# Graph-network kernel on 8 cores: the products of ones left out at the start, and the last two batches' ending in another order

## The chip, the cores and the metric

One Trainium2 chip has two dies of four cores; this kernel runs on all 8 cores. Each core has TensorE (PE, matrix products), VectorE (DVE), ScalarE (ACT), GpSimd (POOL) and SyncE (SP, which issues the transfers here). The metric is the device time in microseconds (us) of the slowest of the 8 cores. The cores exchange nothing: each computes 8 of the 64 graphs ("batches" here).

## The reference, cut to what matters

Per batch there are 128 nodes with 64 features, and a weight for each pair of nodes. An edge network runs on each of the 128 x 128 pairs, its result is summed over one side with the weights, and a node network with a layer norm follows.

```python
e_in = concatenate([innode, outnode])            # x of both ends of a pair
node2edge = relu(e_in @ W_e1 + b_e1)             # 128 wide
edge2edge = relu(node2edge @ W_e2 + b_e2)        # 128 wide, for 128 x 128 pairs
out = einsum('bij,bijh->bjh', adj, edge2edge)
out = relu(out @ W_n1 + b_n1)
out = relu(out @ W_n2 + b_n2)
out = concatenate([x, out]) @ W_out + b_out
x = layernorm(x + out)
```

## The kernel before

**The edge part** takes nearly all of the time. Since `e_in @ W_e1` splits into a term of each end, two small products per batch give v and u (128 x 128 each), and POOL adds them for all pairs (L327), two tiles at a time; ACT applies the relu in place (L365). A tile is 8 nodes j against all 128 nodes i, 1024 columns; a batch has 16 tiles, a core 128. PE multiplies each tile by `W_e2` in two halves of 512 columns (`z_half`, L624), each half as two float32 instructions, into a ring of three tiles of PSUM (`z_ps`). DVE takes a half as soon as it is there (`z_ready`), applies the bias and relu, multiplies by the weights `adj_wide` and sums over i (L518), then gives the space free (`z_free`). Three to four pairs of nodes per tile go in one DVE instruction; ACT then sums the first of each pair alone (L379), and POOL subtracts it from the pair's sum (L309, L339). SP brings the weights chunk by chunk.

**The start.** Nothing can be multiplied until `first_pack` (the weights of u and v and the first batch's x, 97.5 KB) has landed, the first transfer that SP issues. Until then PE runs `keep_busy(12)`: 12 products of a constant of ones in bfloat16, 128 x 256, whose result nobody reads (L694). Then `first_products` makes v and u twice (L575 to L578): early_v and early_u for DVE, first_v and first_u for ACT. DVE and ACT make the first four tiles' `y_ring` node by node (`first_y_of`, L487 and L348), without POOL. Tile 0 is multiplied in four pieces of 256 columns (L621), each as soon as its two nodes are there; tile 1 begins the 512-column form of L624.

**The end.** Batches 6 and 7 are groups 3 and 4 (`LAST - 1` and `LAST`). Batch 6 has layer 0 within the loop over batch 7; its layer 1 (L656), and its output product (L634 and L664, `node_product(LAST - 1, 2)`), come after the loop. Batch 7's node layers are split in columns: the first 112 nodes (`FIRST_OF_0`, `FIRST_OF_1`) can be done while DVE still works on the last two tiles, the last 16 nodes (`REST_OF_0`, `REST_OF_1`) only afterwards. Each layer 0 is two products that accumulate: the bias rows (L676) and the sum times `W_n1` (L679). Layer 1 is L684, batch 7's output product L689. ACT applies the relus (L416, L409). The norm of a batch: ACT squares and sums the output (L426) and takes the reciprocal root (L431); DVE computes `var4` (L530), `error` (L536), `rstd` (L541) and the output `y_out` (L553), and SP stores it (L274). DVE does all four steps of batch 6, then all four of batch 7.

**What sets the order.** Each engine runs its own list, written out by hand; semaphores count how far the others are. `layer_done` and `relu_done` give the place of each node product and relu in these counts.

Of the kernel before, what the change touches and what calls it, by code (L numbers as in the profile page):

```python
# [28 lines left out]
WARM = 12  # L29
# [16 lines left out]
def build_gnn(nc, x_ones, adj_t, adj_rows, adj_n, adj_first, pack, edge_pack, node_pack, out_pack, out):  # L46
# [12 lines left out]
    with ExitStack() as ctx:  # L59
        def sb(name, shape, dt=F32):  # L60
            return ctx.enter_context(nc.sbuf_tensor(name, shape, dt))
# [40 lines left out]
        rstd = sb("rstd", [N, 2])  # L102
# [3 lines left out]
        ones = nc.const_aps.tensor(1.0, [H, 2 * N], BF16)  # L106
# [48 lines left out]
        norm_step = sem("norm_step")  # L155
        stored = [sem(f"stored_{s}") for s in range(2)]
# [48 lines left out]
        def layer_done(g, layer):  # L205

            order = [(h, k) for h in range(LAST) for k in range(3)][:-1]
            order += [(LAST, FIRST_OF_0), (LAST, FIRST_OF_1), (LAST, REST_OF_0), (LAST - 1, 2), (LAST, REST_OF_1), (LAST, 2)]
            return order.index((g, layer)) + 1

# [36 lines left out]
        def _(sp):  # L247
# [23 lines left out]
            def store(g):  # L271
                first, size = GROUPS[g][0], len(GROUPS[g])
                sp.wait_ge(norm_step, NORM * (g + 1))
                sp.dma_start(out[first:first + size].rearrange("b n f -> n b f"), y_out[:, g % 2, 0:size, :]  # L274
                             ).then_inc(stored[g % 2], DMA)
# [66 lines left out]
        def _(act):  # L342
# [130 lines left out]
            roots(LAST)  # L473

        @block.vector
        def _(dve):
# [47 lines left out]
            def norm(g, step):  # L524
                size = len(GROUPS[g])
                total, root = total_of[:, g % 2], root_of(g)
# [5 lines left out]
                if step == 1:  # L532
                    dve.wait_ge(root_done, g + 1)
                    dve.wait_ge(norm_step, NORM * g + 1)
                    for k in range(size):
                        ins = nc.vector.scalar_tensor_tensor(  # L536
                            out=error[:, k:k + 1], in0=var4[:, k:k + 1], scalar=root[:, k:k + 1],
                            in1=root[:, k:k + 1], op0=ALU.mult, op1=ALU.mult)
                if step == 2:
                    dve.wait_ge(norm_step, NORM * g + 2)  # L540
                    ins = nc.vector.scalar_tensor_tensor(  # L541
                        out=rstd[:, 0:size], in0=error[:, 0:size], scalar=3.0, in1=root[:, 0:size],
                        op0=ALU.add, op1=ALU.mult)
                if step == 3:
                    dve.wait_ge(norm_step, NORM * g + 3)
# [20 lines left out]
            for g in (LAST - 1, LAST):  # L566
                for step in range(NORM):
                    norm(g, step)

        @block.tensor  # L570
        def _(pe):
# [101 lines left out]
            def last_layer_0(layer, some, tiles, pieces_set):  # L673
                if layer == REST_OF_0:
                    pe.wait_ge(z_free, freed(ALL - END, 1))
                nc.tensor.matmul(last_ps(layer), b_rows[:], adj_nat[:, B - 1, some], start=True, stop=False)  # L676
                pe.wait_ge(z_free, freed(tiles - 1, 1))
                pe.wait_ge(rest_set, pieces_set)
                nc.tensor.matmul(last_ps(layer), w_n1, agg[:, B - 1, some], start=False, stop=True  # L679
                                 ).then_inc(node_mm, 1)  # L680
# [11 lines left out]
            def keep_busy(times):  # L692
                for _ in range(times):
                    nc.tensor.matmul(rows(z_ps[:, 0, 0:2, :]), ones[:, 0:H], ones, start=True, stop=True)  # L694

            keep_busy(WARM)
# [17 lines left out]
            last_out_x()  # L714
            last_layer_0(FIRST_OF_0, most, ALL - END, B)
            last_layer_1(FIRST_OF_1, most, FIRST_OF_0)
            last_layer_0(REST_OF_0, rest_of, ALL, B + 1)
# [52 lines left out]
```

## Time and profile before

| | |
|---|---|
| time, median of 3 runs | 274.61 us (274.37 to 274.85) |
| the profiled execution, its own time | 274.72 us |
| its slowest core (core 1), first to last instruction | 272.9 us |
| the other cores | 272.4 to 272.8 us |
| outside the span | 1.8 us |
| mean granted TensorE clock by core | 0.881 to 0.886 |
| busy on core 1: PE, DVE, ACT, POOL | 267.8, 247.8, 239.8, 226.3 us |

Times in the rows are us from the start of the span of the core concerned. PE is the engine's products and PEld the loading of its weights, which runs ahead of them. A float32 product shows as two instructions. The granted clock (PEclk) is a share of 2.4 GHz: 1.00 is 2.4 GHz, 0.50 is 1.2 GHz. Before the first clock record of a core the view shows 1.00 whatever the clock is; there the spacing of the products tells it.

### The profile page before, as it was taken

How to read it: one execution, taken by the hardware profiler on the slowest of the kernel's cores; microseconds unless marked ns; L12 is line 12 of the kernel's file. 1: busy time of each engine (PE TensorE's matmuls, PEld its weight loads, DVE VectorE, ACT ScalarE, POOL GpSimd, SP SyncE). 2: the span in 40 equal slices, each digit the busy share in tenths (PEclk: the TensorE clock that was granted, in tenths of full speed). 3: DMA queues.
4: the chain of work that ended last, by engine and by line, in shares of the span. 5: the costliest groups of instructions: out<-in, count | busy, mean ns of one | idle time of the engine just before them, and what ended most of it. 6: DMA issues, size and time to landing. Idle time of an engine off the chain costs nothing.

```text
span 272.9 us, 3914 instructions; the slowest of 8 cores (272.4 to 272.9 us)
## 1 busy us (share of the span) xinstructions
PE 267.8 (98%) x624; PEld 125.3 (46%) x624; DVE 247.8 (91%) x1311; ACT 239.8 (88%) x920; POOL 226.3 (83%) x79
## 2 busy tenths in 40 slices
PE   8999999999999999999999999999999999999993
PEld 7444444444444445444444444444444444544452
DVE  4998999899799887988999979899999999999993
ACT  4999998788889877997989888799999999999994
POOL 3999999989698778796988969889999999999000
PEclk9988888888888888888888888999999999999997
DMA  5999999999999999999886675879999985000000
GB/s 132 303 296 361 341 327 341 345 330 324 342 322 359 322 300 298 324 310 331 274 319 226 251 288 177 270 237 294 299 288 295 306 305 219 0 11 1 0 2 10
DMA packets 12763, 68.78 MB, mean 252 GB/s; under 512 B 2427, under 2 KB 3778, under 8 KB 5314
## 3 DMA queue, kind: packets, MB, share of 16 engines
q1 hardware_dynamic: 12738, 68.53, 75.9%
q14 instruction: 20, 0.16, 0.3%
q8 instruction: 5, 0.08, 0.1%
HBM read 68.26 MB, written 0.26 MB: 251 GB/s over the span
## 4 chain that ended last, share of the span: by engine, by line
PE 97%; DVE 2%; ACT 1%; issue 0%; DVEq 0%; ACTq 0%
PE z_ps L624 89%; PE node_bank L591 1%; PE z_ps L694 1%; PE z_ps L621 1%; DVE prod L518 1%; PE node_bank L652 1%; PE node_bank L648 1%; PE node_bank L664 1%; PE node_bank L634 1%; PE node_bank L656 1%; DVE z_ps L518 0%; ACT prod L379 0%; PE node_bank L577 0%; DVE y_out L553 0%; PE act_bank L684 0%
## 5 line engine op out<-in xcount | busy, mean ns | idle before, releaser
L624 PE MATMUL z_ps<-y_ring,edge_sb 128*128 128x512 f32 x506 | 248.4, 655 | 0.0
L327 POOL TENSOR_TENSOR y_ring<-vu 128x2048 f32<-128x2048 f32 x56 | 201.2, 3608 | 22.4 <-PE z_ps L624 22.3
L518 DVE SCALAR_TENSOR_TENSOR prod<-z_ps,neg_b_e,adj_wide 128x256 f32<-128x256 f32 x392 | 173.8, 483 | 17.0 <-PE z_ps L624 8.1
L624 PEld LDWEIGHTS z_ps<-y_ring,edge_sb 128*128 128x128 f32 x506 | 105.3, 209 | 131.7 <-issue 107.9
L379 ACT ACTIVATE prod<-prod 128x128 f32<-128x128 f32 x392 | 109.7, 343 | 20.9 <-DVE z_ps L518 16.6
L365 ACT ACTIVATE y_ring<-y_ring 128x2048 f32<-128x2048 f32 x62 | 119.4, 1925 | 0.9 <-POOL y_ring L327 0.6
L379 ACT ACTIVATION_READ_ACCUMULATOR prod<-prod 128x1 f32 x392 | 75.3, 202 | 0.0
L518 DVE SCALAR_TENSOR_TENSOR z_ps<-z_ps,neg_b_e,adj_wide 128x128 f32<-128x128 f32 x240 | 75.2, 356 | 0.0
L518 DVE DVE_READ_ACCUMULATOR z_ps<-z_ps,neg_b_e,adj_wide 128x1 f32 x240 | 34.5, 144 | 0.0
L518 DVE DVE_READ_ACCUMULATOR prod<-z_ps,neg_b_e,adj_wide 128x1 f32 x392 | 33.4, 85 | 0.0
L327 POOL TENSOR_TENSOR y_ring<-first_vu 128x2048 f32<-128x2048 f32 x6 | 21.4, 3611 | 3.8 <-ACT first_vu L437 3.8
L309 POOL TENSOR_TENSOR agg<-agg 128x48 f32<-128x48 f32 (+2 forms) x9 | 2.3, 260 | 13.0 <-ACT agg L385 13.0
L348 ACT ACTIVATE y_ring<-first_vu 128x128 f32<-128x128 f32 x16 | 4.8, 389 | 0.0
L426 ACT ACTIVATE squares<-node_bank 128x64 f32<-128x64 f32 x7 | 1.5, 220 | 3.6 <-PE node_bank L664 3.6
L591 PEld LDWEIGHTS node_bank<-x_sb,first_pack 128*128 128x128 f32 x16 | 3.3, 214 | 2.5 <-issue 2.3
L591 PE MATMUL node_bank<-x_sb,first_pack 128*128 128x256 f32 (+1 forms) x16 | 4.3, 396 | 0.0
L487 DVE TENSOR_SCALAR y_ring<-act_bank 128x128 f32<-128x128 f32 x6 | 1.7, 348 | 2.8 <-PE act_bank L576 2.8
L409 ACT ACTIVATE node<-node_bank,node_sb 128x256 f32<-128x256 f32 (+1 forms) x8 | 3.9, 482 | 0.0
L694 PE MATMUL z_ps<-const-bfloat16-1.0 128*128 128x256 bf16 x12 | 2.7, 417 | 0.8 <-PEq L763 0.8
L634 PEld LDWEIGHTS node_bank<-out_sb,x_sb 128*128 128x128 f32 x14 | 2.5, 200 | 1.6 <-issue 1.6
L664 PE MATMUL node_bank<-node_sb,node 128*128 128x64 f32 x14 | 2.8, 284 | 0.0
L530 DVE TENSOR_SCALAR var<-total 128x1 f32<-128x1 f32 x8 | 0.9, 146 | 2.0 <-ACT squares L426 2.0
(83 smaller groups left out, 58.5 us busy)
## 6 DMA issues: line engine op xcount, KB each, us to landing
adj_wide<-adj_t SPq DMA_DIRECT2D x40, 1024.0 KB, 7.3
adj_wide<-adj_rows SPq DMA_DIRECT2D x18, 1024.0 KB, 27.1
adj_wide<-adj_first SPq DMA_DIRECT2D x12, 512.0 KB, 12.9
adj_nat<-adj_n SPq DMA_DIRECT2D x3, 128.0 KB, 18.9
x_sb<-x_ones SPq DMA_DIRECT2D x3, 65.0 KB
out<-y_out SPq DMA_DIRECT2D x3, 64.0 KB, 5.9
node_sb<-node_pack SPq DMA_DIRECT2D x1, 161.0 KB, 23.6
adj_nat<-adj_n SPq DMA_DIRECT2D x2, 64.0 KB, 7.5
```

The costliest lines, as they stand in the source:

```text
L327: nc.gpsimd.tensor_tensor(y, each_v, each_u, ALU.add).then_inc(y_sum, 1)
L348: ins = nc.scalar.activation(first_y_of(j), first_vu[:, 0, :], ACT.Relu, bias=first_vu[:, 1, j:j + 1])
L365: nc.scalar.activation(slot, slot, ACT.Relu).then_inc(y_ready, 1)
L379: ins = nc.scalar.activation(p, p, ACT.Copy, accum_out=to)
L409: nc.scalar.activation(dst[:, 0:cols], node_ps(g)[:, 0:cols], ACT.Relu, bias=bias).then_inc(node_act, 1)
L518: ins = nc.vector.scalar_tensor_tensor(out=prod[:, tile % P_RING, n:last + 1, :] if paired(tile, n) else e, in0=e, scalar=neg_b_e2[:], in1 ...
L591: ins = nc.tensor.matmul(node_bank[:, side * 2 * N:(side * 2 + hi - lo) * N], w, flat(x_sb[:, lo:hi]), start=True, stop=True)
L621: ins = nc.tensor.matmul(rows(z[:, n:n + 2]), w_e2, rows(y[:, n:n + 2]), start=True, stop=True)
L624: nc.tensor.matmul(rows(z), w_e2, rows(y), start=True, stop=True).then_inc(z_ready, 1)
L634: nc.tensor.matmul(dev_ps(g)[:, k * F:(k + 1) * F], x_sb[:, b, :], w_out_x, start=True, stop=False)
L664: mm = nc.tensor.matmul(dev_ps(g)[:, k * F:(k + 1) * F], node2[:, k * N:(k + 1) * N], w_out_h, start=False, stop=True)
L694: nc.tensor.matmul(rows(z_ps[:, 0, 0:2, :]), ones[:, 0:H], ones, start=True, stop=True)
```

## The change

Three edits. The constant `WARM`, `ones` and `keep_busy` go, so PE's first instruction is the first product that needs `first_pack`. On PE, the last 16 nodes' layer 0 (`REST_OF_0`), bias rows and product, is put ahead of layer 1 of the first 112 nodes (`FIRST_OF_1`); the bias rows have a function of their own. And batch 6's last step, output times `rstd`, goes from DVE to ACT, at the end of ACT's list; `rstd` gets a buffer per group, a semaphore `six_normed` tells SP, and `normed` counts DVE's steps less one for batch 7.

```diff
...
-WARM = 12
...
-        ones = nc.const_aps.tensor(1.0, [H, 2 * N], BF16)
...
-            order += [(LAST, FIRST_OF_0), (LAST, FIRST_OF_1), (LAST, REST_OF_0), (LAST - 1, 2), (LAST, REST_OF_1), (LAST, 2)]
+            order += [(LAST, FIRST_OF_0), (LAST, REST_OF_0), (LAST, FIRST_OF_1), (LAST - 1, 2), (LAST, REST_OF_1), (LAST, 2)]
             return order.index((g, layer)) + 1
+
+        def normed(g, steps):
+
+            return NORM * g + steps - (g == LAST)
...
-                sp.wait_ge(norm_step, NORM * (g + 1))
+                if g == LAST - 1:
+                    sp.wait_ge(six_normed, 1)
+                else:
+                    sp.wait_ge(norm_step, normed(g, NORM))
...
             roots(LAST)
+            act.wait_ge(norm_step, normed(LAST - 1, NORM - 1))
+            act.wait_ge(stored[(LAST - 1) % 2], DMA * ((LAST - 1) // 2))
+            rstd = rstd_of[:, (LAST - 1) % 2]
+            nc.scalar.activation(y_out[:, (LAST - 1) % 2, 0, :], dev_ps(LAST - 1)[:, 0:F], ACT.Copy, scale=rstd[:, 0:1]
+                                 ).then_inc(six_normed, 1)
...
-            for g in (LAST - 1, LAST):
-                for step in range(NORM):
-                    norm(g, step)
+            for step in range(NORM - 1):
+                norm(LAST - 1, step)
+            for step in range(NORM):
+                norm(LAST, step)
...
-            def last_layer_0(layer, some, tiles, pieces_set):
+            def last_bias_rows(layer, some):
                 if layer == REST_OF_0:
                     pe.wait_ge(z_free, freed(ALL - END, 1))
                 nc.tensor.matmul(last_ps(layer), b_rows[:], adj_nat[:, B - 1, some], start=True, stop=False)
+
+            def last_layer_0(layer, some, tiles, pieces_set):
                 pe.wait_ge(z_free, freed(tiles - 1, 1))
...
-            def keep_busy(times):
-                for _ in range(times):
-                    nc.tensor.matmul(rows(z_ps[:, 0, 0:2, :]), ones[:, 0:H], ones, start=True, stop=True)
-
-            keep_busy(WARM)
             first_products()
...
             last_out_x()
+            last_bias_rows(FIRST_OF_0, most)
             last_layer_0(FIRST_OF_0, most, ALL - END, B)
+            last_bias_rows(REST_OF_0, rest_of)
+            last_layer_0(REST_OF_0, rest_of, ALL, B + 1)
             last_layer_1(FIRST_OF_1, most, FIRST_OF_0)
-            last_layer_0(REST_OF_0, rest_of, ALL, B + 1)
             node_product(LAST - 1, 2)
```

PE at its start, before the change. `act_bank`, `node_bank` and `z_ps` are banks of PSUM; the bare words in brackets are the semaphores waited for.

```order
1 L694 MATMUL z_ps<-const-bfloat16-1.0 128x256 x12
2 L575 MATMUL act_bank<-first_pack 128x128 [waits pack_blank_set,first_pack_in]
3 L576 MATMUL act_bank<-first_pack 128x6
4 L577 MATMUL node_bank<-first_pack 128x128
5 L578 MATMUL z_ps<-first_pack 128x128
6 L621 MATMUL z_ps<-y_ring,edge_sb 128x256 [waits first_y_dve,edge_pack_in]
```

The same place after the change.

```order
1 L587 MATMUL act_bank<-first_pack 128x128 [waits pack_blank_set,first_pack_in]
2 L588 MATMUL act_bank<-first_pack 128x6
3 L589 MATMUL node_bank<-first_pack 128x128
4 L590 MATMUL z_ps<-first_pack 128x128
5 L633 MATMUL z_ps<-y_ring,edge_sb 128x256 [waits first_y_dve,edge_pack_in]
```

Nothing stands ahead of the first product of `first_pack` any more; what follows is the same.

PE after the last edge product, before the change. The 112 and the 16 are the nodes of batch 7; the forms with 64 columns are the output products.

```order
184 L676 MATMUL act_bank<-adj_nat,b_rows 128x112 [waits first_saved_of,adj_nat_in_4]
185 L679 MATMUL act_bank<-agg,node_sb 128x112 [waits rest_set,z_free]
186 L684 MATMUL act_bank<-node,node_sb 128x112 [waits node_act]
187 L676 MATMUL z_ps<-adj_nat,b_rows 128x16 [waits z_free]
188 L679 MATMUL z_ps<-agg,node_sb 128x16 [waits rest_set,z_free]
189 L634 MATMUL node_bank<-out_sb,x_sb 128x64 [waits node_act]
190 L664 MATMUL node_bank<-node_sb,node 128x64
191 L684 MATMUL z_ps<-node,node_sb 128x16 [waits node_act]
192 L689 MATMUL z_ps<-node_sb,node 128x64 [waits node_act]
```

After the change:

```order
183 L688 MATMUL act_bank<-adj_nat,b_rows 128x112 [waits first_saved_of,adj_nat_in_4]
184 L693 MATMUL act_bank<-agg,node_sb 128x112 [waits rest_set,z_free]
185 L688 MATMUL z_ps<-adj_nat,b_rows 128x16 [waits z_free]
186 L693 MATMUL z_ps<-agg,node_sb 128x16 [waits rest_set,z_free]
187 L698 MATMUL act_bank<-node,node_sb 128x112 [waits node_act]
188 L646 MATMUL node_bank<-out_sb,x_sb 128x64 [waits node_act]
189 L676 MATMUL node_bank<-node_sb,node 128x64
190 L698 MATMUL z_ps<-node,node_sb 128x16 [waits node_act]
191 L703 MATMUL z_ps<-node_sb,node 128x64 [waits node_act]
```

The 16 nodes' layer 0 is now ahead of the 112 nodes' layer 1, which stands behind its wait for DVE's last half.

DVE after its last edge instruction, before the change:

```order
259 L530 TENSOR_SCALAR var<-total 128x1
260 L536 SCALAR_TENSOR_TENSOR error<-var,node_bank 128x1
261 L541 SCALAR_TENSOR_TENSOR rstd<-error,node_bank 128x1
262 L553 TENSOR_SCALAR y_out<-node_bank,rstd 128x64
263 L530 TENSOR_SCALAR var<-total 128x1
264 L536 SCALAR_TENSOR_TENSOR error<-var,z_ps 128x1
265 L541 SCALAR_TENSOR_TENSOR rstd<-error,z_ps 128x1
266 L553 TENSOR_SCALAR y_out<-z_ps,rstd 128x64
```

And the end of ACT's list after the change:

```order
171 L432 ACTIVATE squares,total<-z_ps 128x64
172 L437 ACTIVATE z_ps<-total,four_eps 128x1
173 L483 ACTIVATE y_out<-node_bank,rstd 128x64
```

DVE's first `y_out` is gone from between batch 6's `rstd` and batch 7's `var`, and stands as ACT's last instruction, behind batch 7's root.

## Rows read from the trace of the kernel before

**Rows 1.** The page: the chain that ended last, shares of the span.

```profile
PE 97%; DVE 2%; ACT 1%; issue 0%; DVEq 0%; ACTq 0%
```

**Rows 2.** Timeline, PE of core 1: start us, us, instruction, idle before.

```profile
0.79 2.72 PE L694 MATMUL z_ps<-const-bfloat16-1.0 128*128 128x256 bf16 x12 [0.79 <-PEq L763]
3.30 0.64 PE L575 MATMUL act_bank<-first_pack 128*128 128x128 f32 x2
...
5.01 2.58 PE L621 MATMUL z_ps<-y_ring,edge_sb 128*128 128x256 f32 x8
7.42 3.18 PE L624 MATMUL z_ps<-y_ring,edge_sb 128*128 128x512 f32 x7
```

**Rows 3.** The same of core 7.

```profile
3.69 0.28 PE L576 MATMUL act_bank<-first_pack 128*128 128x6 f32 x2
...
4.78 2.09 PE L621 MATMUL z_ps<-y_ring,edge_sb 128*128 128x256 f32 x8 [0.25 <-DVE y_ring L487]
6.71 3.60 PE L624 MATMUL z_ps<-y_ring,edge_sb 128*128 128x512 f32 x8
```

**Rows 4.** By line, L624 on core 1: ns min/median/max, first and last start.

```profile
L624 PE MATMUL z_ps<-y_ring,edge_sb x25: 698/698/701, 29.3 to 41.9; 128*128 128x512 f32 x25
...
L624 PE MATMUL z_ps<-y_ring,edge_sb x29: 592/592/592, 199.7 to 211.7; 128*128 128x512 f32 x29
```

**Rows 5.** Windows, core 1: busy by engine (PE, PEld, DVE, ACT, POOL), PEclk, DMA, GB/s.

```profile
10.00:11.00 1.00, 1.00 (x4) 0.46 (x3) 1.00 (x7) 1.00 (x3) 1.00 (x1) 0.89 0.99 336
11.00:12.00 1.00, 1.00 (x3) 0.40 (x2) 1.00 (x7) 1.00 (x1) 1.00 (x1) 0.81 0.90 348
...
173.00:174.00 1.00, 1.00 (x4) 0.48 (x3) 0.99 (x5) 0.73 (x3) 1.00 (x1) 0.93 1.16 314
```

**Rows 6.** Spans and clocks of cores 1 and 7.

```profile
core 1: 272.9 us, clock 0.881
...
core 7: 272.4 us, clock 0.882
```

**Rows 7.** DMA landings, core 1: of the issues in the first 8 us, and of the stores.

```profile
edge_sb<-edge_pack SPq DMA_DIRECT2D x1, 64.5 KB, 2.1
...
DMA to landing us min/median/max: 1.5/1.7/7.2
```

**Rows 8.** Who waited for whom, core 2, first 10 us: total, times, longest.

```profile
PEld act_bank L575 <- DMA first_pack<-pack: 0.3, 1, 0.3
```

**Rows 9.** Timeline of the start, core 1: SP's first issue and weight load of L575.

```profile
0.75 0.43 SPq L277 DMA_DIRECT2D first_pack<-pack  x1
...
3.09 0.55 PEld L575 LDWEIGHTS act_bank<-first_pack 128*128 128x128 f32 x2
```

**Rows 10.** Timeline of the end, core 1, from DVE's last edge instruction.

```profile
266.92 0.14 DVE L518 DVE_READ_ACCUMULATOR z_ps<-z_ps,neg_b_e,adj_wide 128x1 f32 x1
...
267.15 0.30 PEld L676 LDWEIGHTS z_ps<-adj_nat,b_rows 128*128 128x128 f32 x2
...
267.38 0.30 PEld L679 LDWEIGHTS z_ps<-agg,node_sb 128*128 128x128 f32 x2
...
267.82 0.28 ACT L416 ACTIVATE node<-z_ps,node_sb 128x16 f32<-128x16 f32 x1 [0.67 <-PE z_ps L679]
...
268.14 0.30 PEld L684 LDWEIGHTS z_ps<-node,node_sb 128*128 128x128 f32 x2
...
268.58 0.28 ACT L416 ACTIVATE node<-z_ps,node_sb 128x16 f32<-128x16 f32 x1 [0.24 <-PE z_ps L684]
...
269.81 0.27 ACT L431 ACTIVATE z_ps<-total,four_eps 128x1 f32<-128x1 f32 x1
269.84 0.28 DVE L553 TENSOR_SCALAR y_out<-node_bank,rstd 128x64 f32<-128x64 f32 x1
270.04 0.14 DVE L530 TENSOR_SCALAR var<-total 128x1 f32<-128x1 f32 x1
270.15 1.24 SPq L274 DMA_DIRECT2D out<-y_out  x2
270.30 0.22 DVE L536 SCALAR_TENSOR_TENSOR error<-var,z_ps 128x1 f32<-128x1 f32 x1
```

More of the change, by code:

```diff
@@ L101, in build_gnn @@
         error = sb("error", [N, 2])
-        rstd = sb("rstd", [N, 2])
+        rstd_of = sb("rstd", [N, 2, 2])
         four_eps = sb("four_eps", [N, 1])
@@ L155, in build_gnn @@
         norm_step = sem("norm_step")
+        six_normed = sem("six_normed")
         stored = [sem(f"stored_{s}") for s in range(2)]
@@ L525, in norm @@
                 size = len(GROUPS[g])
-                total, root = total_of[:, g % 2], root_of(g)
+                total, root, rstd = total_of[:, g % 2], root_of(g), rstd_of[:, g % 2]
                 if step == 0:
@@ L533, in norm @@
                     dve.wait_ge(root_done, g + 1)
-                    dve.wait_ge(norm_step, NORM * g + 1)
+                    dve.wait_ge(norm_step, normed(g, 1))
                     for k in range(size):
@@ L539, in norm @@
                 if step == 2:
-                    dve.wait_ge(norm_step, NORM * g + 2)
+                    dve.wait_ge(norm_step, normed(g, 2))
                     ins = nc.vector.scalar_tensor_tensor(
@@ L544, in norm @@
                 if step == 3:
-                    dve.wait_ge(norm_step, NORM * g + 3)
+                    dve.wait_ge(norm_step, normed(g, 3))
                     if g >= 2:
```

## The prediction

> **What bounds the kernel now.** I read the chain that ended last first: PE is 97% of it [rows 1]. Then the spacing of the edge products by line: at a granted clock of 0.81 a float32 instruction of 512 columns starts every (41.9 - 29.3) / 24 = 0.525 us, at 1.00 every (211.7 - 199.7) / 28 = 0.43 us [rows 4], and both are back to back: PE never waits for DVE, ACT or POOL over 20 and more instructions. So whatever delays the edge products at the start moves the whole stream, and the end with it. The windows give the stages: full clock until about 10.4 us, 0.81 until about 173.4 us, then 1.00 to the end [rows 5].
>
> The start needs more care, because the view has no clock record there. The 12 products of ones take (3.30 - 0.79) / 12 = 0.21 us each for 256 columns [rows 2]. At a column per clock that is 1.2 GHz: PE starts the kernel at half clock. Where it rises can be read from tile 0, eight instructions of 256 columns (L621). On core 1 they take 7.42 - 5.01 = 2.41 us [rows 2]; with 0.43 us each at 1.2 GHz and 0.215 us at 2.4 GHz, 3.2 of the eight were slow, so the clock rose at about 5.01 + 3.2 x 0.43 = 6.4 us. On core 7 the same eight start at 4.78 and end at 6.71, some waits for DVE's nodes among them, and already the small products after 3.69 us are fast [rows 3]: there the clock rose at about 3.6 us. Counted from PE's first product at 0.79, the rise came 2.8 to 5.6 us later, by core. And it shows in the end: core 7 has a span of 272.4 us, core 1, the latest riser and slowest core, 272.9 [rows 6].
>
> **The ones, first term.** What is removed lies ahead of everything and computes nothing. Two things change.
>
> First, PE can start on `first_pack` when that lands, not at 3.09 [rows 9]. When it lands no row says for core 1. SP issues it at 0.75 [rows 9]; the next transfer, two thirds its size, needed 2.1 us from issue to landing [rows 7], which gives 2.85. Bounds: on core 2 PE waited 0.3 us for it after the ones, so it landed about 3.3 there [rows 8]; on the early side the shortest landing of a transfer of this kernel, 1.5 us for a store of 32 KB [rows 7], gives 2.25. I take 2.85, so products, v, u and tile 0 start 0.24 us sooner: tile 0 at 4.77 in place of 5.01. The chain there is PE's own (the four small products), so it does follow; the DVE and ACT nodes start sooner with it.
>
> Second, the clock. If it rises after PE has been at work for as long as before, the lag of 2.8 to 5.6 us now counts from 2.85 and not from 0.79. The rise comes 2.06 us later on each core, on core 1 at 6.4 + 2.06 = 8.46. While the clock is at half, tile 0 and its followers gain half a microsecond of full-clock work per microsecond. The stream behaves as if it had started, at full clock, at the middle between its start and the rise: before at (5.01 + 6.4) / 2 = 5.70, after at (4.77 + 8.46) / 2 = 6.61. That is **0.91 us later**, all on PE's chain. Nothing covers it: DVE takes its first tile when it has made its own nodes, and PE, which must be only just ahead then, stays the later of the two from there on. At 0.81 the lag is a longer time (1.1 us) but the same number of columns, and at the end it is 0.91 us again. Bounds: landing at 2.25 gives 0.31 us, at 3.3 (no sooner start, rise 2.5 us later) 1.25 us.
>
> Here the Trainium skill bears on the choice. Its page "TensorE: Matmul & The Clock Gate", Part 1, says that half clock is the default state and that sustained matmul activity releases it; the rows agree, 0.21 us per product of ones at first and 0.43 us for 512 float32 columns later. By that rule dropping the ones speaks against the change, and by the 0.91 us above. The same page says that a peak-current limit takes a die to 13/16 once three of its cores run dense products, that all-ones operands don't trip it, and that it holds while the load lasts. The trace agrees on the share (0.81) and not on the last point: it ended at about 173.4 with the products running on. By the rule on ones the limit's start at 10.4 us would stay where it is, as the edge stream starts at nearly the same time.
>
> **The 16 nodes' layer 0 ahead, second term.** DVE's last instruction ends at 266.92 + 0.14 = 267.06 [rows 10]. Before, PE then still had the 112 nodes' layer 1 and the bias rows in hand, and loaded the weights of the 16 nodes' sum at 267.38. Now it waits with both bias rows done and loads at 267.06 + 0.04 = 267.10 (0.04 us is the handover from ACT's relu, 267.82 + 0.28, to PE's load at 268.14). The relu of these 16 follows 0.44 us after the load, as before (267.38 to 267.82), so at 267.54, done at 267.82. Behind the wait stand the 112 nodes' layer 1, batch 6's two output products and the 16 nodes' layer 1; loads follow one another every 0.23 us (267.15 to 267.38), so the last of them loads at 267.10 + 4 x 0.23 = 268.02. It was 268.14, when it waited for ACT. The layer 1 of the 112 that is now held up by DVE's last half starts 0.4 us later (267.33) and its relu ends by about 268.2, ahead of the 16 nodes' last relu at 268.46: that covers it. So PE's cadence becomes the bound and **0.12 us** is gained. Bounds: nothing, if the handover or cadence is slower by 0.03 us per product; 0.28, if loads follow without a gap.
>
> **Batch 6's last step by ACT, third term.** DVE's y_out of batch 6 starts at 269.84 and keeps `var` of batch 7 until 270.04, `error` until 270.30 [rows 10]. ACT had the root of batch 7 done at 269.81 + 0.27 = 270.08. Without y_out, `var` goes at about 269.84 and `error` starts with the root, at 270.11: **0.19 us** sooner, and batch 7's rstd, y_out and store with it. What ACT takes over starts behind its root at 270.08, some 0.28 us (its relus of 16 columns take that), and ends at 270.36; nothing stands behind it on ACT. SP issues batch 6's store then, at 270.39 instead of 270.15, and batch 7's store stands behind it. An issue takes about 270.15 + 1.24 - 271.06 = 0.33 us, so SP is free at 270.72, and batch 7's y_out comes at 270.84: covered, with 0.1 us to spare. If ACT's step took 0.4 us, store 7 would wait and the gain would fall to about 0.1. Bounds 0.05 and 0.25.
>
> **Sum.** +0.91 - 0.12 - 0.19 = +0.60 us on the profiled execution, 274.72 to 275.32. The median of the runs lies 0.11 below that execution, so I forecast 274.61 + 0.60 = **275.2 us**. A measurement of this kernel can tell about 0.2% (0.55 us) from no change, so the forecast sits just over that mark.
>
> **Rivals.**
>
> A. The clock rises when it did before, because what moves it is not the work since the first product. Then the ones were idle ballast: the stream starts 0.24 us sooner at half clock, worth 0.12 us, and the end gives 0.31: 274.61 - 0.43 = 274.2 us. Faster, though below the mark. For it: core 7 and core 1 ran the same ones at the same times and rose 2.8 us apart, so something beside the work counts, and a core whose rise falls at 6.4 us might do so again. Against: neither of them rose before it had worked 2.8 us. The change breaks even where the rise moves by 0.86 us in place of 2.06 (half of it, less 0.12, against 0.31).
>
> B. The stretch at 0.81 begins later with the load, by up to 2 us, but ends where it did. Each microsecond less of it gives back 0.19 us of work, so 0.38 us: 274.61 + 0.22 = 274.8 us. If it has a fixed length (163 us here), a later start gives nothing back, and my sum stands. The rule on operands of ones, above, is against it too.
>
> C. The rise is later than I think on the slowest of 8 cores, or `first_pack` is late: 1.25 us in place of 0.91 and the end worth only 0.15, 274.61 + 1.1 = 275.7 us.
>
> D. The stretch at 0.81 starts otherwise altogether (missing, or a second one): some us either way. No row is for it.
>
> **How the numbers follow.** My forecast (274.95 to 275.45) 0.45; A 0.18; B 0.17; C 0.17; D 0.03. For 8 in 10 the range goes from 274.2 to 275.8. Slower by over 0.2% (beyond 275.16) is half of my forecast's share and a little more, C, and some of D: 0.45. Faster by over 0.2% (below 274.06) is the lower part of A: 0.12. Within: 0.43. The forecast itself lies just beyond the mark.
>
> **What would show it.** On PE of the slowest core, tile 0's eight instructions of 256 columns start near 4.8 and take over 3 us (3.4 if all are slow) where they took 2.41; the first 512-column instructions are 0.86 us apart and the rise comes at 5.7 to 8.5 us, by core. If instead tile 0 ends at 7.4 or sooner on every core, A holds. The windows show the start and end of the 0.81: both later by the same time for my sum, only the first for B. In the end, the load of the 16 nodes' sum comes 0.04 us after DVE's last instruction, the last 16-node layer 1 0.96 us after it (1.08 before), and batch 7's error 0.03 us after the root (0.22 before). Wrong would be a wait of SP on ACT's step, or of PE on POOL's last subtraction, which ended before DVE here.

## The result, and the profile after: 28.5 us faster, since the stretch at 0.81 is gone

| | before | changed |
|---|---|---|
| time, median of 4 runs each | 274.49 us (274.20 to 274.85) | 245.97 us (245.90 to 246.27) |
| ratio, 95% interval | | 0.896 (0.8948 to 0.8971) |
| the profiled execution, its own time | 274.72 us | 246.27 us |
| its slowest core, span | core 1, 272.9 us | core 1, 244.5 us |
| mean granted clock by core | 0.881 to 0.886 | 0.992 to 0.999 |

An execution in which only one die's cores are slow counts as disturbed and is left out of the ratios, but the counts of executions below take in all of them.

The forecast was 275.2 us. The two edits of the end are there as foretold, near their sizes, and so is the later rise of the clock, on core 1 at nearly twice its size; what decides the time is something that the forecast left at 3 in 100 without a price, its case D.

The page's rows on the changed kernel, on the whole span and the granted clock in 40 slices (9 is 0.9 and more), then the chain that ended last:

```profile
PE 237.1 (97%) x612; PEld 113.9 (47%) x612; DVE 234.2 (96%) x1310; ACT 234.9 (96%) x921; POOL 225.0 (92%) x79
...
PEclk9999999999999999999999999999999999999997
...
PE 95%; DVE 2%; DMA 1%; ACT 0%; issue 0%
...
L636 PE MATMUL z_ps<-y_ring,edge_sb 128*128 128x512 f32 x506 | 220.5, 594 | 0.0
```

PE is still the bound (95% of the chain). The same 506 instructions of the edge stream now start every 0.43 us throughout. Windows of core 1 (as [rows 5]) and the edge instruction by line (as [rows 4]):

```profile
10.00:11.00 1.00, 1.00 (x4) 0.52 (x3) 1.00 (x7) 1.00 (x3) 1.00 (x1) 1.00 0.85 303
11.00:12.00 1.00, 1.00 (x4) 0.42 (x3) 1.00 (x7) 1.00 (x1) 1.00 (x1) 1.00 1.17 356
173.00:174.00 1.00, 1.00 (x4) 0.52 (x3) 1.00 (x7) 1.00 (x3) 1.00 (x1) 1.00 0.96 287
...
L636 PE MATMUL z_ps<-y_ring,edge_sb x29: 592/592/593, 29.7 to 41.7; 128*128 128x512 f32 x29
```

From 29.7 to 41.7 us there are 28 steps of 0.43 us, where before there were steps of 0.525. That is where the gain lies. 163 us of the time before ran at 0.8125 of full clock, so 163 x 0.1875 = 30.6 us were lost in it. Core 1's span is 28.4 us shorter, and the sum closes: tile 2 starts 1.7 us later (10.84 in place of 9.14), the end gives back 0.43, and the stream at full clock gains a little less than the clock alone would give. By the starts of the products, tiles 40 to 60 take 36.52 us where 0.8125 x 44.66 would be 36.29; over the 74 tiles of the old stretch that makes 0.9 us. (What holds it is not shown; DVE and ACT are now busy 96% of the span.) 30.6 - 1.7 + 0.43 - 0.9 = 28.4.

The start, PE of core 1 (as [rows 2]):

```profile
3.21 0.79 PE L587 MATMUL act_bank<-first_pack 128*128 128x128 f32 x2 [3.21 <-DMA first_pack<-pack]
3.80 0.43 PE L588 MATMUL act_bank<-first_pack 128*128 128x6 f32 x2
4.08 0.77 PE L589 MATMUL node_bank<-first_pack 128*128 128x128 f32 x2
4.65 0.63 PE L590 MATMUL z_ps<-first_pack 128*128 128x128 f32 x2
5.08 3.71 PE L633 MATMUL z_ps<-y_ring,edge_sb 128*128 128x256 f32 x8
```

The eight instructions of tile 0 start at 5.08 and end, with the next tile's start, at 8.58: 3.5 us, all eight at 1.2 GHz (2.41 us before). By the clock records the cores rise at 6.8 to 9.7 us, 3.9 to 6.5 us after their first product; before it was 3.65 to 6.3. `first_pack` lets PE start at 2.86 to 3.29 us by core.

The end on core 1 (as [rows 10]), from DVE's last edge instruction:

```profile
238.89 0.14 DVE L529 DVE_READ_ACCUMULATOR z_ps<-z_ps,neg_b_e,adj_wide 128x1 f32 x1
...
239.09 0.30 PEld L693 LDWEIGHTS z_ps<-agg,node_sb 128*128 128x128 f32 x2 [0.58 <-DVE z_ps L529]
...
239.30 0.30 PEld L698 LDWEIGHTS act_bank<-node,node_sb 128*128 128x128 f32 x2
...
239.52 0.28 ACT L422 ACTIVATE node<-z_ps,node_sb 128x16 f32<-128x16 f32 x1 [0.40 <-PE z_ps L693]
...
239.97 0.30 PEld L698 LDWEIGHTS z_ps<-node,node_sb 128*128 128x128 f32 x2
...
240.41 0.28 ACT L422 ACTIVATE node<-z_ps,node_sb 128x16 f32<-128x16 f32 x1 [0.23 <-PE z_ps L698]
...
241.56 0.15 DVE L541 TENSOR_SCALAR var<-total 128x1 f32<-128x1 f32 x1
241.56 0.27 ACT L437 ACTIVATE z_ps<-total,four_eps 128x1 f32<-128x1 f32 x1
241.76 0.30 ACT L483 ACTIVATE y_out<-node_bank,rstd 128x64 f32<-128x64 f32 x1
241.86 0.22 DVE L547 SCALAR_TENSOR_TENSOR error<-var,z_ps 128x1 f32<-128x1 f32 x1
242.09 0.86 SPq L280 DMA_DIRECT2D out<-y_out  x2
```

The load of the 16 nodes' sum follows DVE by 0.06 us (239.03 to 239.09), the last 16-node layer 1 by 0.94 us (1.08 before), and `error` of batch 7 starts 0.03 us after the root's end at 241.83. The span's end is 5.45 us after DVE's last edge instruction and was 5.88 after it.

### The profile page after: what moved, and what is told of

Its sections match the earlier page's. It is cut to its first block, busy times and chain, and to the rows that moved or that the text cites. A ratio compares the mean times of both kernels' runs of the same rounds, so it can differ in the third digit from the quotient of the medians.

```text
span 244.5 us, 3890 instructions; the slowest of 8 cores (242.9 to 244.5 us)
## 1 busy us (share of the span) xinstructions
PE 237.1 (97%) x612; PEld 113.9 (47%) x612; DVE 234.2 (96%) x1310; ACT 234.9 (96%) x921; POOL 225.0 (92%) x79
## 4 chain that ended last, share of the span: by engine, by line
PE 95%; DVE 2%; DMA 1%; ACT 0%; issue 0%
PE z_ps L636 88%; PE z_ps L633 1%; PE node_bank L603 1%; DMA first_pack<-pack 1%; DVE z_ps L529 1%; DVE prod L529 1%; PE node_bank L676 1%; PE node_bank L660 1%; PE node_bank L664 1%; PE node_bank L646 1%; PE node_bank L668 1%; PE act_bank L587 0%; PE node_bank L589 0%; PE z_ps L703 0%; PE z_ps L590 0%
## 5 line engine op out<-in xcount | busy, mean ns | idle before, releaser
L636 PE MATMUL z_ps<-y_ring,edge_sb 128*128 128x512 f32 x506 | 220.5, 594 | 0.0
L529 DVE SCALAR_TENSOR_TENSOR prod<-z_ps,neg_b_e,adj_wide 128x256 f32<-128x256 f32 x392 | 168.7, 483 | 2.3 <-issue 1.7
L636 PEld LDWEIGHTS z_ps<-y_ring,edge_sb 128*128 128x128 f32 x506 | 96.1, 191 | 114.3 <-issue 96.2
L371 ACT ACTIVATE y_ring<-y_ring 128x2048 f32<-128x2048 f32 x62 | 122.0, 1968 | 1.1 <-POOL y_ring L333 0.8
L385 ACT ACTIVATION_READ_ACCUMULATOR prod<-prod 128x1 f32 x392 | 85.7, 241 | 0.0
L529 DVE DVE_READ_ACCUMULATOR prod<-z_ps,neg_b_e,adj_wide 128x1 f32 x392 | 34.0, 87 | 0.0
L587 PE MATMUL act_bank<-first_pack 128*128 128x128 f32 x2 | 0.8, 500 | 3.2 <-DMA first_pack<-pack 3.2
L633 PE MATMUL z_ps<-y_ring,edge_sb 128*128 128x256 f32 x8 | 3.7, 645 | 0.0
L603 PE MATMUL node_bank<-x_sb,first_pack 128*128 128x256 f32 (+1 forms) x16 | 3.7, 353 | 0.0
L633 PEld LDWEIGHTS z_ps<-y_ring,edge_sb 128*128 128x128 f32 x8 | 2.5, 330 | 0.6
```

What stands on the lines that cost most here:

```text
L371: nc.scalar.activation(slot, slot, ACT.Relu).then_inc(y_ready, 1)
L385: ins = nc.scalar.activation(p, p, ACT.Copy, accum_out=to)
L529: ins = nc.vector.scalar_tensor_tensor(out=prod[:, tile % P_RING, n:last + 1, :] if paired(tile, n) else e, in0=e, scalar=neg_b_e2[:], in1 ...
L603: ins = nc.tensor.matmul(node_bank[:, side * 2 * N:(side * 2 + hi - lo) * N], w, flat(x_sb[:, lo:hi]), start=True, stop=True)
L633: ins = nc.tensor.matmul(rows(z[:, n:n + 2]), w_e2, rows(y[:, n:n + 2]), start=True, stop=True)
L636: nc.tensor.matmul(rows(z), w_e2, rows(y), start=True, stop=True).then_inc(z_ready, 1)
```

## The experiments

The runs fall into five groups, each measured on one chip with the kernel before beside them. Besides the profile, each run gives the mean clock of every core in every execution, and that proved to be the measure that matters. In four of the five groups a core has either about 0.88 (a stretch of some 162 us at 0.81 in it) or some 0.99 and more (none), and cores 0-1, 2-3, 4-5 and 6-7 always go together: the stretch belongs to a **pair of cores**. The metric is the slowest core, so one pair with it (a slow pair below) is enough for 274 us.

### Undo parts of the change

The first four runs were: the kernel before without the ones and nothing else; the changed kernel with the ones back; and, in the changed kernel, 8 products of zeros or of ones after a wait for a memset.

```diff
-            keep_busy(WARM)
             first_products()
```

> The kernel before with the call of keep_busy(12) left out and nothing else changed, so it has the old end. Theory T (the ones bring on the stretch at 0.81, which lasted 163 us before): no stretch, clock near 0.99, time that of the changed kernel plus what the two edits of the end give, 246.0 + 0.3 = 246.3 us. Rival E (the stretch goes with the edits of the end, or by chance between executions): about 275 us with the stretch.

Measured: 246.26 to 246.80 us in 4 executions, the kernel before on the same chip 273.86 to 274.46 in 7. In this first group leaving out the ones alone makes the gain but for the 0.4 us of the end.

```diff
...
+            keep_busy(12)
             first_products()
```

> The changed kernel with the 12 products of ones put back at the start; the two edits of the end stay. Theory T: the stretch at 0.81 is back from about 10 us to 173 us, mean clock 0.88, time 274.5 - 0.3 = 274.2 us. Rival E: no stretch, about 245 us, since the clock would rise some 2 us sooner than in the changed kernel.

Measured: 273.77 to 274.10 in 4 executions, each with at least one pair at 0.88. The spans and clocks of all cores in its profiled execution:

```profile
core 0: 242.5 us, clock 0.994
core 1: 243.1 us, clock 0.997
core 2: 243.0 us, clock 0.998
core 3: 243.2 us, clock 0.996
core 4: 271.8 us, clock 0.883
core 5: 272.0 us, clock 0.882
core 6: 272.0 us, clock 0.882
core 7: 271.6 us, clock 0.888
```

The same program with the same ones ran 243 us on four cores and 272 us on the other four. Both numbers stood side by side here; in the profiled execution of the kernel before all four pairs happened to be slow, which hid it.

The two with another 8 products differ only in what is multiplied:

```diff
+            def keep_busy(times):
+                for _ in range(times):
+                    nc.tensor.matmul(rows(z_ps[:, 0, 0:2, :]), zeros[:, 0:H], zeros[:], start=True, stop=True)
+
+            pe.wait_ge(zeros_set, 1)
+            keep_busy(8)
             first_products()
```

> The changed kernel with 8 bfloat16 products of a tile of zeros (128 x 256, same form as the ones) ahead of the first products, after the memset of that tile, so from about 1.45 us to 3.1 us. Theory T-rise (it counts that PE is at work early, so that the clock rises early; operands are indifferent): stretch at 0.81 as with ones, about 274 us. Theory T-operands (the operands' switching counts): no stretch; the clock still rises 1 to 2 us sooner than in the changed kernel and the time is 245.0 to 245.9 us.

> The partner of the run with zeros: the same 8 products at the same place after the same wait, but of ones. Theory T-operands: the stretch at 0.81 comes, about 274 us, while the run with zeros has none. Theory T-rise: same result as the run with zeros, whichever that is; if both have no stretch, the 0.7 us later start or the 4 products less are enough to avoid it.

Measured: 273.82 to 274.11 with zeros (4 executions, all with slow pairs, 8 of 16 pairs), 273.69 and 273.93 with ones (2 executions, 4 of 8 pairs). In the profiled execution with zeros, where cores 2 to 7 had no stretch:

```profile
core 0: 272.0 us, clock 0.883
core 1: 271.5 us, clock 0.887
core 2: 243.5 us, clock 0.993
```

So the counts show no difference between idle products of zeros and of ones, the only two tried. That PE is at work before `first_pack` lands does make one, with 8 or 12 such products.

### When the clock rises, and what is multiplied then

In the profiled executions so far, the clock records give the moment of the rise on every core. There are 16 pairs with early work on PE (the kernel before and the last three runs). In the nine slow ones both cores had risen by 6.3 us; in six of the seven fast ones one core rose after 6.4 us, and the seventh had 3.9 and 6.28. (A later run had a fast pair with 4.4 and 5.9 us, so in these traces the stretch came only with an early rise, and not with each.) Three runs asked what of the early rise it is. With 30 ones the first product of `first_pack` comes 2.2 to 3.4 us later than with 12, while the rise stays where it was; the edit is against the run with 12:

```diff
-            keep_busy(12)
+            keep_busy(30)
```

> The changed kernel with 30 products of ones at the start in place of 12 or none: the first product of first_pack, the edge stream and with it DVE's, ACT's and POOL's work begin some 2.5 us later than with 12, while the clock still rises 3.6 to 6.4 us after the start. Seen so far: a pair of cores (0-1, 2-3, 4-5, 6-7) goes to 0.81 together, and did so only where both had risen by 6.3 us. Theory 'early full clock' (full clock on both cores while the first tiles are made counts, wherever on the time axis): all pairs go to 0.81, at 12.5 to 13.5 us, time 276 us. Theory 'since PE's start' (what counts is the time since PE began): all or some pairs, at 10 to 11 us. Theory 'steps that coincide' (the clock's rise and the start of the other engines must fall within about a microsecond of each other): no pair, time about 247.5 us.

Zeros in place of `W_e2` for the first six tiles, or all, with the 12 ones at the start (`no_w` is a tile of zeros that DVE sets):

```diff
...
             def z_half(tile, half):
...
+                w = no_w[:] if tile < 6 else w_e2
...
-                    nc.tensor.matmul(rows(z), w_e2, rows(y), start=True, stop=True).then_inc(z_ready, 1)
+                    nc.tensor.matmul(rows(z), w, rows(y), start=True, stop=True).then_inc(z_ready, 1)
...
+            keep_busy(12)
             first_products()
             pe.wait_ge(edge_pack_in, DMA)
+            pe.wait_ge(no_w_set, 1)
```

> The changed kernel with the 12 products of ones back, and the edge products of tiles 0 to 5 multiplied by a tile of zeros in place of W_e2 (that part of the output is wrong, the instructions and their times are the same). Theory 'current of the first tiles' (what TensorE draws at full clock in the first tiles counts): no pair goes to 0.81, about 244.8 us. Theory 'steps' (the clock's rise as such counts, not what is multiplied): one or more pairs go to 0.81 near 10.5 us, about 274 us.

> As the run with zeros for tiles 0 to 5, but for all 128 tiles. If zeros for six tiles only put the stretch off to a later time, this one has none at all and takes about 244.8 us. If this one has the stretch too (about 274 us), the operands of the edge products have no part in it.

Measured, and first a surprise: in this second group the kernel **before** took 247.63 to 248.06 us in four of five executions (261.45 in one). In the four its cores had mean clocks of 0.98 to 0.99, which points to stretches on all pairs, but short ones. With 30 ones, 249.84 to 249.94 us; tile 0 and windows of core 4 in its profile:

```profile
7.72 2.09 PE L634 MATMUL z_ps<-y_ring,edge_sb 128*128 128x256 f32 x8 [0.25 <-DVE y_ring L499]
...
15.00:16.00 1.00, 1.00 (x3) 0.38 (x2) 1.00 (x5) 0.93 (x1) 1.00 (x2) 1.00 0.95 247
16.00:17.00 1.00, 1.00 (x3) 0.45 (x2) 1.00 (x9) 1.00 (x2) 1.00 (x1) 0.81 1.04 316
...
30.00:31.00 1.00, 1.00 (x3) 0.42 (x2) 0.90 (x5) 1.00 (x1) 1.00 (x1) 0.81 1.09 369
31.00:32.00 1.00, 1.00 (x3) 0.41 (x3) 1.00 (x7) 1.00 (x6) 1.00 (x1) 0.96 0.89 295
```

It came at 15 to 16 us and lasted 5.9 to 15.2 us, by pair, on all four pairs. It is the same 0.81, and later than the 10.0 to 11.0 us of the other traces, so it isn't tied to PE's first instruction. Nor does it keep its distance from the edge stream: it begins 8.0 to 8.7 us after the stream's start here, 4.9 to 6.2 us after it in the others. All eight cores had risen 1.8 to 3.1 us before the stream's start, so the third theory's forecast of no pair failed for this short stretch. How long it lasts may be another matter than whether it comes: about 162 us in the other groups, here a tenth or less. With zeros for six tiles there was none (245.01 and 245.24 us); with zeros for all tiles 245.03 to 246.08 and once 249.14, with clocks of 0.974 to 0.979 on cores 0 to 3. That one was not traced; if it had a stretch, its 3.65 us above another execution's 245.49 would take some 3.65 / 0.1875 = 19 us at 0.81, an estimate, and zeros in every tile would not have kept it away. This second group alone couldn't tell the theories apart for long stretches, so 30 ones and zeros in six tiles were run again later.

### More executions, and the price of the end's edits

> The changed kernel itself, beside the runs of this call. How long the stretch at 0.81 lasts is not the same on each chip: 161 to 164 us on two, 6 to 15 us on one. Without the ones no pair of cores has had it yet, in 8 executions. Theory 'clock rise too early' (the stretch comes only where both cores of a pair rise by about 6.3 us): none here either, 245.9 to 246.3 us, whatever the time of the kernel before is on this chip (274 or 248).

> The kernel before without the ones, old end, for the price of the end's edits on one chip. In the traces batch 7's stored result comes 5.86 us after DVE's last edge instruction here and 5.44 us after it in the changed kernel: 0.42 us slower than the changed kernel, 246.4 us.

The order edit alone is the first run's kernel with the change's `last_bias_rows`, its order on PE and in `layer_done`, and nothing of `six_normed`:

> No ones, the 16 late nodes' first layer ahead as in the changed kernel, batch 6's last step still by DVE. By the traces the order is worth 0.13 us of the 0.42 (ACT's last relu comes 1.38 in place of 1.51 us after DVE's end) and ACT's step the rest: 0.29 us slower than the changed kernel, 0.13 faster than without both.

> The run with ones and with zeros for W_e2 in tiles 0 to 5 once more (part of the output is wrong). Theory 'current of the first tiles': no pair at 0.81, 245.0 to 245.3 us, also if the kernel before takes 274 us on this chip. Theory 'steps': the stretch as in the kernel before.

Measured, with the kernel before at 274.23 to 274.73 in 11 executions:

| | executions, us |
|---|---|
| the changed kernel | 245.63, 245.89, 246.03, 246.13 |
| no ones, old end | 246.08, 246.58, 247.47, and 274.64, 274.78, 274.94, 274.96 |
| no ones, order edit alone | 246.18 to 246.51 in five, 274.75 in one |
| 12 ones, zeros for tiles 0 to 5 | 244.90, 246.02 |

Two things follow. Leaving out the ones makes the stretch rare and doesn't abolish it: four of seven executions of the old end had one slow pair. My expectation was wrong for this kernel. Whether the old end has a part in that these counts don't tell (4 of 44 pairs with it, 2 of 80 with the other two ends). And the end's edits are small beside it; they are better read from the traces. From DVE's last edge instruction to the span's end it takes 5.84 to 5.98 us with the old end, 5.71 with the order alone (7 of 8 cores), 5.43 to 5.46 with both (7 of 8). The order is worth 0.13 to 0.15 us and ACT's step 0.27.

### Which tiles, and how many ones

> With the 12 ones, and the edge products of tiles 0 and 1 alone (PE's first 16 instructions of the stream, about 5 to 9 us) multiplied by zeros; that part of the output is wrong. Theory 'draw': what counts is what a pair of cores draws at full clock before about 9 us, in addition to the rest. Then few or no pairs at 0.81, as with zeros for tiles 0 to 5. If what counts is the draw just before the stretch begins (10.4 us, tiles 2 and 3), pairs go to 0.81 as with ones alone, 63% of them in the kernel before, time near 274 us.

> The counterpart: with the 12 ones, tiles 0 and 1 with their own weights, tiles 2 to 5 (about 9 to 17 us) multiplied by zeros. If the draw before 9 us is enough, pairs go to 0.81 as with ones alone, about 274 us; if the draw just before 10.4 us counts, none does, 245.0 us.

> The changed kernel with 5 products of ones (0.8 to 1.9 us) and then PE idle until first_pack has landed. Theory 'rise too early': the clock then rises nearly as late as without ones (6 to 9.5 us) and pairs go to 0.81 rarely, near 246 us. If the ones as such do it, by PE being at work at 1 us, as often as with 12, about 274 us.

> The control of this call: the changed kernel with all 12 ones and its own weights. On a chip with long stretches some 6 of 10 pairs of cores at 0.81 and every execution's slowest core in one, 274 us; where the stretches are short (the kernel before at 248 us) all cores for some 10 us.

The edits are the same two as above with `tile < 2`, with `2 <= tile < 6`, and `keep_busy(5)`. Measured, with the kernel before at 273.98 to 274.24 in 7 executions:

| | executions, us | slow pairs |
|---|---|---|
| zeros in tiles 0 and 1 | 244.88, 290.33 | 2 of 8 |
| zeros in tiles 2 to 5 | 244.98, 273.24, 273.36, 274.59 | 5 of 16 |
| 5 ones | 245.91, 245.98 | 0 of 8 |
| 12 ones (control) | 273.53 to 274.08 in five, 295.68 in one | 13 of 24 |

With either half of the zeros the stretch still comes. It came more rarely than in the control, but with so few executions only its presence is certain. The two executions of 290 us and more had pairs at mean clocks of 0.82 to 0.85, so 0.81 for most of their length: even with long stretches the length isn't fixed. With 5 ones PE is at work from 0.79 us too, but idle again until `first_pack`; the clock rose at 6.2 to 9.2 us and there was none. That points at the early rise and not at the early work as such, on 8 pairs.

### The two open points once more

> 30 ones again, on a chip where the stretch may be long: PE's clock is up on all cores before the first edge product, the whole program is 2.5 to 3.4 us later. Theory 'full clock before the first tiles' (the more full-clock work in the first tiles the more often): more pairs of cores at 0.81 than with 12 ones (so far 58 of 96), near 277 us. Theory 'rise and start of the others must coincide': none, 247.4 us.

> 12 ones, zeros for the weights of tiles 0 to 5 (that part of the output is wrong), for more executions: so far none of 16 pairs at 0.81, against 5 of 16 with zeros in tiles 2 to 5 and 1 or 2 of 8 in tiles 0 and 1. Theory 'draw of the first tiles': still none or hardly any, 245.0 us. If 3 or more pairs in 10 have it, the draw has at most a part.

> The changed kernel for more executions. The three kernels without ones had the stretch in 5 of 100 pairs so far, all on one chip, the changed kernel in none of 32. If 5 in 100 holds for it too, one execution in five has a slow pair and takes 274.5 us, the others 245.9; if it has none again, the other two kernels' five stay unexplained.

Measured, with the kernel before at 273.95 to 274.56 in 11 executions: 30 ones 247.46, 247.73, 247.76 and 298.26; zeros for tiles 0 to 5 244.86 to 245.53 in four; the changed kernel 245.80 to 246.15 in five and 274.44 in one. The two dies in the profiled execution with zeros for tiles 0 to 5:

```profile
die 0 (median of its cores): 243.0 us, clock 0.995
die 1 (median of its cores): 242.9 us, clock 0.995
```

With 30 ones PE runs tile 0 at full clock from the start, timeline of core 1:

```profile
0.79 4.99 PE L709 MATMUL z_ps<-const-bfloat16-1.0 128*128 128x256 bf16 x30 [0.79 <-PEq L780]
5.61 0.39 PE L588 MATMUL act_bank<-first_pack 128*128 128x128 f32 x2
...
6.92 2.09 PE L634 MATMUL z_ps<-y_ring,edge_sb 128*128 128x256 f32 x8 [0.25 <-DVE y_ring L499]
8.85 1.45 PE L637 MATMUL z_ps<-y_ring,edge_sb 128*128 128x512 f32 x3
```

More full clock in the first tiles made the long stretch rarer than with 12 ones (2 of 16 pairs against 6 in 10), the opposite of what the theory "full clock before the first tiles" wants. But it did come, in the execution of 298.26 us, where the other theory wants none.

The zeros for six tiles leave the early rise as it was: in the traces of their two last runs both cores of all eight pairs had risen by 6.0 us, and tile 0 starts at 4.75 to 5.05 us, as with 12 ones alone. Where all tiles had their own weights, with 8 or 12 ones and long stretches, 10 of the 12 traced pairs with both cores up by 6.3 us had the stretch, and none of the 8 others. With the zeros it is none of 8. What they do not tell is whose part it is: DVE and ACT too then work on sums of zeros for these tiles.

All executions outside the group with short stretches, by what PE does before `first_pack`, with the slow pairs (mean clock below 0.95); the runs with zeros in two or four tiles are above:

| | executions | with a slow pair | slow pairs |
|---|---|---|---|
| 12 ones (kernel before 36, changed kernel with the ones 10) | 46 | 46 | 107 of 184 |
| 8 ones or zeros from 1.5 us | 6 | 6 | 12 of 24 |
| 5 ones | 2 | 0 | 0 of 8 |
| none (changed 14, old end 11, order alone 6) | 31 | 6 | 6 of 124 |
| 30 ones | 4 | 1 | 2 of 16 |
| 12 ones, zeros for tiles 0 to 5 | 6 | 0 | 0 of 24 |

(The first measurement of the kernel before is not in it; only its profiled execution has its clocks told here, four slow pairs of four.) The changed kernel itself: 1 of 14 executions, 1 of 56 pairs.

## Why the prediction was wrong

**The step that failed** is the treatment of the stretch at 0.81 as a given. "The windows give the stages: full clock until about 10.4 us, 0.81 until about 173.4 us, then 1.00 to the end" was read rightly, and then only a shift of it was weighed (case B). Its loss of time stood in the sum as unchanged, a term put at nothing with no row that says so. That it might be missing stood in case D, "some us either way. No row is for it", with 0.03; D names what came, but without a mechanism or a price, and that is no merit. It was worth 28.5 us, some 30 times the largest term of the sum. A row bore on it: the stretch ended at 173.4 with the stream running on, and the same stream with the same engines then ran 95 us at 1.00 without a second one. So the load by itself did not suffice for 0.81; something else had to have a part, and how the program begins, which the change edits, was a candidate. Also its price stood in the rows: 163 us at 0.1875 less is 30.6 us.

**The page's rule on the limit** was used on the wrong side. The Trainium skill, "TensorE: Matmul & The Clock Gate", Part 1, lets a peak-current limit act on a die once three cores run dense products, and hold while the load lasts. The measurements differ and decide: the stretch came by pairs of cores, not dies; it ended under load; and a start without the ones mostly escapes it with all eight cores dense. The same page says that all-zero or all-ones operands don't trip the limit. For the edge products the counts agree, with zero weights in six tiles (0 of 24 pairs slow). But idle products of zeros or ones ahead of real ones make it frequent, half of their pairs slow. The prediction took the page's rule on ones to mean that removing them leaves the stretch in place, and that inference failed.

**The first term** had its direction right and its size too small. Without the ones the clock does rise later: 6.8 to 9.7 us in place of 3.65 to 6.3. That it counts from PE's first product is not the whole of it: with 5 ones that product is at 0.79 us, and the cores rose at 6.2 to 9.2 us all the same. I had put the shift at 2.06 us; on core 1 it was 3.4, since `first_pack` let PE start at 3.21 there, not at 2.85, and the lag itself was 6.5 us, not 5.6; that execution's tile 2 was 1.7 us late and not 0.9, beyond the upper bound of 1.25. It was also the slowest of four. By times, with and without ones on one chip, same end, it is 245.93 (the changed kernel, median of six, one of them with a slow pair) less 245.18 (ones with zeros for six tiles, median of four) = 0.75 us, against the 0.91 forecast; in the other group that has both it is 245.96 less 245.46 (two executions) = 0.50 us.

**The second term**, the order: 0.12 forecast, 0.13 to 0.15 measured, by the steps foretold (handover 0.06 in place of 0.04, the cadence of loads as the bound).

**The third**, ACT's step: 0.19 forecast, 0.27 measured, just beyond my bound of 0.25. I read it on core 1, where batch 7's root was late, since the clock fell at 269.12, within its output product (0.52 us long from 268.91, 0.43 on most cores). In the run with the order edit alone, on core 1, from the root's start to `error` it is 0.56 us; in the changed kernel 241.56 to 241.86, 0.30:

```profile
241.15 0.26 ACT L431 ACTIVATE z_ps<-total,four_eps 128x1 f32<-128x1 f32 x1
...
241.71 0.22 DVE L536 SCALAR_TENSOR_TENSOR error<-var,z_ps 128x1 f32<-128x1 f32 x1
```

SP's queue was no matter: the second store was issued 0.03 us after batch 7's y_out.

**Rivals.** A fell: the rise did move. B fell: there was no stretch to end at its old time. C's condition came on core 1, a late `first_pack` and a late rise, and cost 1.7 us where C has 1.25; its time supposes the stretch. Without the stretch on either side, the sum would have come to about +0.75 - 0.42 = +0.33 us, or +0.08 by the other group, against the +0.60 forecast.

**What is shown and what stays open.** Shown: 12 early products make the stretch frequent (107 of 184 pairs against 6 of 124 with none), and 8 do so with zeros as with ones (12 of 24); with zeros for the weights of the first six tiles the long stretch did not come (0 of 24, where 12 ones alone have 58 in 100); with 30 ones, which put the clock's rise well ahead of the edge stream, it was rarer (2 of 16). Argued only: that it takes both steps at about the same time, the rise to 2.4 GHz and the start of the dense products with the other engines' work. With 12 ones the rise (3.4 to 6.8 us) lies around the stream's start at 5 us; without ones it comes after it by 1.7 us and more; with 30 ones it comes before it, by 1.5 us or more. The counts of long stretches fit. The traced execution with 30 ones in the group with short stretches doesn't: the rise was 1.8 to 3.1 us ahead of the stream on every core, and all four pairs had a stretch, a short one. And six executions with none at all and one with 30 had a long one; none of these was traced, so when their cores rose isn't known. Open too: why one group had stretches of 6 to 15 us and the others of some 162 us (it isn't shown to be the chip: that group and the next, with long ones, were both on the chip numbered 4), why three executions (290.33, 295.68 and 298.26 us) stayed at 0.81 nearly throughout, and how to keep the 0.5 to 0.75 us of an early rise without the risk.

## What to carry to other kernels

If the granted clock has a long stretch at 0.81 that ends while the same load goes on, don't take it as the fixed price of the load: look at the first 10 us, and look at all cores over several executions, since pairs of cores may run the same program with and without it. Filler products that bring the clock up early can cost far more than they save; here they would save 0.5 to 0.75 us and cost 28. A median over four executions hides a rare slow pair, so count the executions.

## What the runs showed that I had not expected

- The stretch goes by pairs of cores (0-1, 2-3, 4-5, 6-7), in every execution seen.
- Within one execution, the same program took 243 us on one pair and 272 us on the next.
- It lasts 160.5 to 164.3 us in five traces of four kernels and 6 to 15 us in another, in each case at 0.81, and within a pair equally long to 0.01 us.
- With the weights of the first six tiles of 128 set to zero, tiles that take some 11 us, the time is 244.9 to 246.0 us in place of 274.
